# Queries copied into a PSUM bank for VectorE's score products, and one bank instead of two for the denominators' spreads

**Profile.** One profiled execution on the slowest core, in us unless ns is written; L12 is line 12 of the kernel. 1 busy time (PEld: TensorE's weight loads), 2 busy tenths in 40 slices (PEclk: granted clock), 3 DMA queues, 4 the chain that ended last, 5 costly groups with the idle time before them and its releaser, 6 DMA issues.

```text
span 8716.7 us, 167645 instructions
## 1 busy us (share of the span) xinstructions
PE 7386.4 (85%) x60172; PEld 3650.1 (42%) x60877; DVE 5256.0 (60%) x8044; ACT 2296.6 (26%) x6466; POOL 3662.0 (42%) x2669
## 2 busy tenths in 40 slices
PE   6888888888888888888888888888879999999998
PEld 2434444344443444434444444443434444444444
DVE  6888887878888788888788887888740000000000
ACT  1222222222222222222222222222223333333333
POOL 4555555555565555555565555555510000000000
PEclk8888888888888898988888898888889999999999
DMA  0000000000000000000000000000000000000000
GB/s 13 12 11 11 16 11 11 11 11 17 11 11 11 11 16 11 11 11 13 15 11 11 11 14 13 11 11 11 13 16 22 26 22 22 22 24 22 22 22 22
DMA packets 149312, 128.84 MB, mean 15 GB/s; under 512 B 16024, under 2 KB 116512, under 8 KB 149280
## 3 DMA queue, kind: packets, MB, share of 16 engines
q1 hardware_dynamic: 149280, 128.43, 4.8%
HBM read 78.07 MB, written 50.33 MB: 15 GB/s over the span
## 4 chain that ended last, share of the span: by engine, by line
PE 39%; issue 30%; DVE 23%; ACT 4%; DMA 2%; POOL 2%; DVEq 1%; SPq 0%; POOLq 0%; ACTq 0%
PE ps L547 7%; PE ps L755 5%; DVE prod_d L1070 5%; PE ps L634 4%; PE ps L792 4%; PE ps L824 3%; PE ps L711 2%; DMA out<-hs 2%; PE ps L605 1%; DVE win L1294 1%; DVE win L1283 1%; PE ps L754 1%; PE ps L558 1%; POOL hs L361 1%; PE ps L695 1%
## 5 line engine op out<-in xcount | busy, mean ns | idle before, releaser
L494 POOL TENSOR_TENSOR prod_p<-q,k_pad 128x512 f32<-128x512 f32 x768 | 1218.2, 1614 | 525.1 <-PE ps L634 515.5
L291 DVE TENSOR_SCALAR ps<-hs,tiny 128x256 f32<-128x256 f32 x128 | 93.7, 733 | 2118.3 <-ACT hs L345 2114.6
L333 PE MATMUL ps<-spread,ident_b 128*128 128x512 bf16 x3415 | 1328.2, 390 | 0.2 <-issue 0.2
L325 PE MATMUL ps<-hs,v_rec 128*32 128x8 f32 x32768 | 1017.9, 186 | 211.6 <-ACT hs L345 208.9
L345 ACT ACTIVATE hs<-ps 128x8 f32<-128x8 f32 x4096 | 725.9, 177 | 1521.6 <-PE ps L325 1521.6
L325 PEld LDWEIGHTS ps<-hs,v_rec 128*32 128x32 f32 x32768 | 644.8, 108 | 1115.5 <-ACT hs L345 1115.0
L361 POOL TENSOR_TENSOR hs<-hs 128x256 f32<-128x256 f32 x128 | 109.2, 853 | 2137.8 <-ACT hs L345 2137.8
L1283 DVE TENSOR_TENSOR ev<-ps,v_pad 128x512 f32<-128x512 f32 x1280 | 838.5, 685 | 219.2 <-PE ps L711 219.2
L711 PE MATMUL ps<-eT,spread 120*128 120x512 bf16 x1600 | 607.6, 433 | 375.9 <-DVE win L1283 362.0
L482 POOL TENSOR_TENSOR rs<-var,minus_half 128x4 f32<-128x4 f32 (+1 forms) x256 | 322.6, 1260 | 1362.4 <-DVE var L1041 1323.6
L792 PE MATMUL ps<-win,wproj 128*128 128x512 f32 x1152 | 697.8, 691 | 211.4 <-DVE win L1294 208.8
(11 more groups left out here) (209 smaller groups left out, 11956.7 us busy)
## 6 DMA issues: line engine op xcount, KB each, us to landing
xh<-x_halo SPq DMA_DIRECT2D x64, 384.0 KB, 3.2
xres<-x_halo SPq DMA_DIRECT2D x64, 256.0 KB, 3.4
xb_scratch<-xb SPq DMA_DIRECT2D x64, 256.0 KB, 3.5
wx_scratch<-wx SPq DMA_DIRECT2D x64, 256.0 KB, 2.0
hs<-wx_scratch SPq DMA_DIRECT2D x32, 512.0 KB, 3.9
hs<-xb_scratch SPq DMA_DIRECT2D x32, 512.0 KB, 4.2
out<-hs SPq DMA_DIRECT2D x32, 512.0 KB, 4.9
ok<-valid SPq DMA_DIRECT2D x64, 20.0 KB, 1.7
```

The costliest lines, as they stand in the source:

```text
L325: m = pe.matmul(psZ[32 * g:32 * g + 32, h, IMGS * j:IMGS * (j + 1)], v_rec[:, 32 * g:32 * g + 32], prev, start=False, stop=True, skip_grou ...
L333: pe.matmul(ps[:, 7, :], ident_b[:], spread[:, 0:4, :], start=True, stop=True, skip_group_check=True)
L494: pl.tensor_tensor(rows(prod_p[:, n % POOL_RING, :]), rows(q[:]), head_shift(k_pad, SEQ[BY_POOL[n]]), ALU.mult).then_inc(S["prod_pool"], 1)
```

**Starting point.**

| what | us |
|---|---|
| time, median of 3 (lowest to highest) | 8712.11 (8711.7 to 8715.83) |
| the profiled execution: its time / its span | 8718.41 / 8716.7 |
| busy: TensorE, VectorE, ScalarE, GpSimd | 7386.4, 5256.0, 2296.6, 3662.0 |
| share of the chain that ended last: TensorE, VectorE, GpSimd | 39%, 23%, 2% |
| of it, VectorE's products (line 1070) | 5% |
| of it, the reductions (line 634) | 4% |
| mean granted TensorE clock | 0.907 |

**Reference program.**

```python
patches = jnp.stack([x[:, :, i:i + Ho, j:j + Wo] for i in range(K) for j in range(K)], axis=2)
...
q, k, v = (qkv[0], qkv[1], qkv[2])
attn = jax.nn.softmax(jnp.einsum('bhpd,bhqd->bhpq', q, k) * hd ** (-0.5), axis=-1)
o = jnp.einsum('bhpq,bhqd->bhpd', attn, v)
o = o @ w_proj.T + b_proj
o = _layernorm(o, ln2_g, ln2_b)
```

**Modification.** Once the values of a chunk are copied out, ScalarE copies its queries into PSUM bank 5, and VectorE's products read them there; GpSimd's still read the copy in SBUF. Bank 5 had been the second of two banks for the spread denominators: these now go to bank 4 alone, so a spread waits for the multiplication of the window just ahead. The second window's deviations are also spread into bank 5, and wait until VectorE's products are done.

```diff
+        psW = ps[:, 4, :]
+        psQ = ps[:, 5, :]
...
             def r_spread(i, n):
 
-                b = n % 2
-                if n < 2:
+                if n == 0:
                     pe.wait_ge(S["ev_ready"], (i + 1) * OFFS)
                 else:
-                    pe.wait_ge(S["win_ready"], i * WINS + n - 1)
-                pe.matmul(psB[:, b, :], spread[0:gr, n % KW, :], rT[:, n // KW, :], start=True, stop=True)\
+                    pe.wait_ge(S["win_ready"], i * WINS + n)
+                pe.matmul(psW, spread[0:gr, n % KW, :], rT[:, n // KW, :], start=True, stop=True)\
                     .then_inc(S["r_spread"], 1)
...
-            def rs_spread(i, n):
+            def rs_spread(i, n, front):
 
                 if n < 2:
                     pe.wait_ge(S["rsv_ready"], 2 * i + 1)
                     pe.wait_ge(S["win_ready"], (i + 1) * WINS)
+                    if n == 1 and front:
+                        pe.wait_ge(S["prod_dve"], (i + 2) * len(BY_DVE))
...
                     ac.activation(v_pad[:, :, HALO:HALO + IMG].rearrange("p (b r) c -> p b r c", b=2), halves,
                                   ACT.Identity, bias=bqkv[:, 2:3]).then_inc(S["v_ready"], 1)
+
+                    ac.wait_ge(S["q_ready"], i + 1)
+                    ac.activation(psQ, q[:], ACT.Copy).then_inc(S["q_psum"], 1)
...
-                        ve.wait_ge(S["q_ready"], i + 1)
+                        ve.wait_ge(S["q_psum"], i + 1)
...
-                    ve.tensor_tensor(rows(prod_d[:, n % DVE_RING, :]), rows(q[:]), head_shift(k_pad, SEQ[kk]),
+                    ve.tensor_tensor(rows(prod_d[:, n % DVE_RING, :]), rows(psQ), head_shift(k_pad, SEQ[kk]),
                                      ALU.mult).then_inc(S["prod_dve"], 1)
...
-                            ve.tensor_tensor(o_w, o_w, psB[:, n % 2, :], ALU.mult).then_inc(S["win_ready"], 1)
+                            ve.tensor_tensor(o_w, o_w, psW, ALU.mult).then_inc(S["win_ready"], 1)
```

More of the change, by code:

```diff
@@ L190, in program @@
             x_loaded ok_loaded xres_loaded
-            pre_mean pre_cent pre_sq pre_var pre_v pre_rs pre_bc pre_xn k_mm k_ready v_mm v_ready q_mm q_ready
+            pre_mean pre_cent pre_sq pre_var pre_v pre_rs pre_bc pre_xn k_mm k_ready v_mm v_ready q_mm q_ready q_psum
             prod_dve prod_pool reduced s2_ready s_turned smax_ready es_ready e_ready e_hi e_rest e_mid e_lo
@@ L800, in round_pe @@
                         if main:
-                            rs_spread(i, 0)
-                            rs_spread(i, 1)
+                            rs_spread(i, 0, front)
+                            rs_spread(i, 1, front)
                             turn_var(i, 1)
-                            rs_spread(i, 2)
+                            rs_spread(i, 2, front)
                             var_y(i, WINS - 1)
@@ L814, in round_pe @@
                             if n + 3 < WINS:
-                                rs_spread(i, n + 3)
+                                rs_spread(i, n + 3, front)
                         if front and n == WINS - 2:
```

**Estimate beforehand.** The prediction took the reductions to wait for GpSimd's products as well as VectorE's. Per round, 1.2 us gained less 0.5 us lost gave 0.7 x 64 = 45 us: 8670 us, range 8590 to 8735 us.

**Outcome.** Faster: a run takes 2.6% less time than it did.

The changed kernel takes 8493.19 us (median of 4 runs, 8456.2 to 8505.15) against 8712.44 us: a ratio of 0.974, 95% interval 0.9714 to 0.9765. It is 219 us faster, 3.4 us in each of 64 rounds; the spans of the two profiled executions, 8716.7 and 8489.4 us, differ by 227 us.

A forecast was written before the change was run, and what follows sets the result against it.

The forecast's parts named there:

- VectorE's product falls to about 685 ns: VectorE's query-by-shifted-key products: each falls from 962 to about 685 ns, 230 us of VectorE's time, 3.6 us a round.
- The reduction needs it too: TensorE's reduction also needs GpSimd's product, staying near 1.47 us, so the wait ends only some 0.6 us sooner.
- The gain of 1.2 us a round: Contended groups, where VectorE's and GpSimd's products run together: about 1.2 us gained per round, before the single bank's loss.
- The loss of 0.5 us a round for one bank: Next window's spread waits for the current multiplication, delaying first projection, reduction and GpSimd's next start: 0.5 us lost per round.
- ScalarE's copy off the path: ScalarE's extra copy of the queries into PSUM: claimed to be off the path, with no cost counted.

**Why the prediction was right about the product and the size of the cost, and wrong about the gain.**

The prediction said 8670 us, within 8590 to 8735; the kernel took 8493.19. The main cause of the gain is that VectorE's score products no longer lose time to GpSimd's: 962 to 678 ns each. TensorE reduces the products in eight groups a round, and in groups 2 and 3, where VectorE's products had stood beside GpSimd's, its reductions follow VectorE's products, so this time lay on the path. When only the four VectorE products of groups 2 and 3 read the queries from SBUF again, the kernel took 8714.12 us, all of the gain gone, and in a round of its trace TensorE started both groups' reductions 0.12 and 0.13 us after VectorE's slowed pair. Of this, 2.09 us a round came back in the windows, where the products are, and 1.60 us ahead of them, with TensorE longer at half clock.

- **VectorE's product falls to about 685 ns: right.** It was 678, within 671 to 692 over all 832, beside GpSimd or not. The Trainium skill, "SBUF — State Buffer", section "Who interferes with whom", has the rule: an instruction of VectorE with two inputs in SBUF contends with a GpSimd instruction that reads SBUF, and one with at most one such input, outside VectorE's two-port modes, does not. The trace agrees on both: 1414 ns on average for the four products read from SBUF, 679 for the others in the same kernel.
- **"The reduction needs it too": the step that failed.** The prediction took GpSimd's pair, running beside VectorE's, to be the pair that the same reduction waits for, and so let the wait end only 0.6 us sooner. GpSimd works ahead through 7 buffers; its pair beside group 2 was for groups 4 and 5. What a reduction needs of GpSimd had ended at least 9.3 us before VectorE's last product in every group of rounds 3 to 62 of the kernel before. In a round of the changed kernel's trace the reductions of group 2 began 0.43 us before GpSimd's pair beside it ended. Making these two GpSimd products twice left the reductions of group 2 almost where they were (7.64 against 7.59 us after the first window), although the kernel slowed to 8640.97 us, in the first place by 1.73 us a round in VectorE's column sums, which then contended in the products' stead. Which product stands next to a wait on the timeline does not tell which product the wait is for; the ring's depth and the order of the reductions do.
- **The gain of 1.2 us a round: mis-sized for that reason.** From the first window's multiplication to the softmax's maximum a round at full clock took 35.86 us before and 33.01 us after: 2.85 us less, with the single bank's cost already in it. VectorE's own saving of 3.7 us did not all arrive: three of its column sums between the groups, now beside GpSimd, went from 679, 696 and 1214 ns to 1241, 1216 and 1013 ns, 0.9 us more.
- **A term that was missing: the granted clock.** Another 0.75 us a round came from the stretch ahead of the windows, from the first residual sum to the first window's multiplication, where the engines' code is unchanged but for one copy of ScalarE. Its length goes with TensorE's granted clock, full or half (2.4 or 1.2 GHz): at 13.7 us of half clock it took 42.15 us on average in the kernel before (15 of 60 rounds) and 42.2 us in the changed one (33 rounds), at 17.1 us 44.31 (15 rounds) and 44.30 (14). The other 30 rounds of the kernel before had 20.5 us and took 45.7; the changed kernel has none of these. The change moved the average from 17.92 to 15.15 us of half clock. (The other 13 rounds of the changed kernel, with 16.9 us of half clock, took 46.9 us for another reason, told in the last section; without them the average is 42.8 us and not 43.71.) With groups 2 and 3 read from SBUF it rose to 20.02 us, and 1.60 us a round came back there. Why a change in the windows shifts the clock's pattern was not tried and stays open.
- **The loss of 0.5 us a round for one bank: right in size, in part by luck.** With the single bank alone the kernel took 8749.05 us, 0.54 us a round more than before. The step was that the spread delays the first projection and the reduction behind it; they came 0.24 and 0.38 us later. But only 0.25 us of the loss shows in the windows; 0.17 us shows in the stretch ahead of them, with 0.45 us more at half clock.
- **ScalarE's copy off the path: nothing speaks against it.** It ran 0.59 us a round while VectorE was at its row sums; it was not tried by itself.

The errors did not offset each other: the loss came out at its size, and the gain was 4.0 us a round instead of 1.2 (from 8749.05 us with the single bank alone to 8493.19 with the queries in PSUM as well).

**What to carry to other kernels.**

Where VectorE and GpSimd both multiply from SBUF at the same time, copying the operand that VectorE reads again and again into a free PSUM bank can take it out of the contest: here one copy of 0.59 us served 13 products and saved 3.7 us of VectorE's time. Before you say that another engine's slow instruction will hold the consumer instead, work out which of its results the consumer takes next: with a deep ring it may be several groups ahead. And where TensorE's clock changes level within a round, what is gained or lost in one stretch can bring more of the same in another (here 2.86 and 0.75 us a round, and 2.09 and 1.60 us when the four products were put back), so compare stretches at the same granted clock first.

**What the runs showed of the hardware.**

- Two products of VectorE and two of GpSimd that overlapped took 3.49 us together before the change (from 3015.67 to 3019.16 us in the round shown of the kernel before). The shortest of each kind in that trace are 0.676 and 1.080 us, and two of each add up to 3.51 us: they took turns and gained nothing by running side by side. The Trainium skill, "SBUF — State Buffer", section "Who interferes with whom", calls this an exclusive lock; the sum agrees.
- The turns are not always fair. In 13 of 60 rounds of the changed kernel VectorE's row sum over 1,536 elements, begun while GpSimd was at its first seven products, took 7.2 us instead of 1.8 to 2.7, and GpSimd ran these products at 8.13 / 7 = 1.16 us each, near its shortest. The timeline of one such round:

```profile
1086.87 8.13 POOL L496 TENSOR_TENSOR prod_p<-q,k_pad 128x512 f32<-128x512 f32 x7
...
1089.39 7.23 DVE L1189 TENSOR_TENSOR vs<-hs 128x1536 f32<-128x1536 f32 x1
...
1097.27 2.08 PE L758 MATMUL ps<-xg,ew 128*128 128x512 f32 x2 [4.94 <-DVE xg L1258]
```

  GpSimd was through at 1095.00 us and VectorE's sum at 1096.62, 1.62 us later; alone it takes 1.75 us, so nearly all of it ran behind GpSimd's last product. TensorE idled for 4.94 us. In these 13 rounds the stretch ahead of the windows, from the first residual sum to the first window's multiplication, took 46.9 us, 4.7 more than the shortest. The kernel before has this long sum, outside the first rounds, not once in the 60 rounds; what decides between the two ways was not found.
